# One batch's scaling, one down product, one turn and one residual placed elsewhere between two layers of a gated attention block

**Profiler page.** The page is one execution under the profiler, slowest core; times in us unless marked ns, Lnnn a source line. Parts: engine busy times, 40 slices in busy tenths (PEclk is TensorE's granted clock), DMA queues, the critical chain, the costliest instruction groups (busy, mean ns, idle before and its releaser), DMA issues. The chain is left out here.

```text
span 341.3 us, 4469 instructions
## 1 busy us (share of the span) xinstructions
PE 280.4 (82%) x1424; PEld 161.6 (47%) x1424; DVE 250.4 (73%) x538; ACT 192.5 (56%) x303; POOL 134.9 (40%) x274
## 2 busy tenths in 40 slices
PE   0989899899989779985007869899998998999994
PEld 0648544455434345331005757664654654444462
DVE  5699875887996388889988976986596693441834
ACT  1583366556476746769589731546555446665232
POOL 6669893760050411870000249821386207131100
PEclk9999999999999999997556999999999999999998
DMA  7840100020000000000000010220001000000004
GB/s 203 298 179 9 69 32 10 20 80 10 1 8 3 0 0 2 1 0 0 1 0 0 2 54 38 94 100 2 10 25 77 8 0 10 1 1 2 0 1 123
DMA packets 9687, 12.55 MB, mean 37 GB/s; under 512 B 896, under 2 KB 5376, under 8 KB 9664
## 3 DMA queue, kind: packets, MB, share of 16 engines
q1 hardware_dynamic: 9232, 11.80, 9.7%
q10 hardware_dynamic: 432, 0.47, 0.8%
HBM read 4.27 MB, written 1.05 MB: 16 GB/s over the span
## 5 line engine op out<-in xcount | busy, mean ns | idle before, releaser
L773 ACT ACTIVATE sb_pr<-ps_score 128x512 f32<-128x512 f32 (+1 forms) x148 | 82.3, 583 | 58.7 <-PE ps_score L986 49.2
L1334 DVE TENSOR_REDUCE sb_nm<-ps_top 128x3 f32<-128x462 f32 (+2 forms) x168 | 96.0, 626 | 26.0 <-PE ps_top L954 13.8
L954 PE MATMUL ps_top<-sb_Kd,sb_Q 128*128 128x462 f32 (+3 forms) x240 | 69.7, 349 | 4.4 <-DVE sb_nm L1334 3.1
L986 PE MATMUL ps_score<-sb_Q,sb_Kd 128*128 128x512 f32 x119 | 54.4, 467 | 1.3 <-ACT sb_pr L773 1.0
L954 PEld LDWEIGHTS ps_top<-sb_Kd,sb_Q 128*128 128x128 f32 x240 | 42.6, 188 | 17.9 <-DVE sb_nm L1334 12.8
L986 PEld LDWEIGHTS ps_score<-sb_Q,sb_Kd 128*128 128x128 f32 x119 | 22.2, 188 | 31.7 <-ACT sb_pr L773 23.5
L1018 PE MATMUL ps_pv<-sb_pr,sb_V 128*32 128x512 f32 x256 | 34.1, 605 | 0.0
L627 POOL TENSOR_SCALAR sb_var<-sb_mv 128x4 f32<-128x4 f32 x16 | 3.2, 198 | 75.1 <-DVE sb_mv L1297 74.7
L621 POOL TENSOR_SCALAR_AFFINE_SELECT sb_pr<-sb_pr 128x512 f32<-128x512 f32 x16 | 10.5, 659 | 46.4 <-ACT sb_pr L773 46.4
L1354 DVE STREAM_TRANSPOSE sb_oq<-ps_pv 128x512 f32<-128x512 f32 x16 | 10.8, 700 | 12.4 <-PE ps_pv L1018 12.3
L644 POOL TENSOR_SCALAR sb_xn<-sb_xr,sb_nmean,sb_rstd 128x128 f32<-128x128 f32 x44 | 19.1, 448 | 1.2
(11 more groups left out here) (180 smaller groups left out, 561.6 us busy)
## 6 DMA issues: line engine op xcount, KB each, us to landing
sb_Q<-sb_qh SPq DMA_DIRECT2D x16, 256.0 KB, 2.3
sb_Q<-sb_ql SPq DMA_DIRECT2D x8, 256.0 KB, 3.5
sb_xr<-x SPq DMA_DIRECT2D x4, 256.0 KB, 8.1
out<-sb_xr SPq DMA_DIRECT2D x4, 256.0 KB, 2.5
sb_wsb<-w SPq DMA_DIRECT2D x1, 704.0 KB, 9.4
sb_wf<-wffn SPq DMA_DIRECT2D x1, 576.0 KB, 9.5
sb_wkr<-wkr SPq DMA_DIRECT2D x2, 256.0 KB, 7.1
sb_Q<-sb_nmT SPq DMA_DIRECT2D x16, 32.0 KB
```

Source lines behind the costliest of these rows:

```text
L773: act.activation(pr[:, k % PRING, q0:T], score_bank(B * layer + b, t)[:, q0:T], ACT.Exp, scale=SCALE).then_inc(exp_r, 1)
L954: ins = pe.matmul(cols[:, c0:c1, :], Q4[n % 3][:, g, P * qt:P * qt + P], Kd[n % 3][:, g, j:j + c1 - c0, 0:keys], start=True, stop=not mask ...
L986: ins = pe.matmul(ps[:, :], Kd[n % 3][:, g, j, 0:P], Q4[n % 3][:, g, :], start=True, stop=True, skip_group_check=True)
L1334: dve.tensor_reduce(nm[:, :, :].rearrange("p t h -> p (t h)")[:, f0:f0 + heads], top[k % MRING][:, 0:keys * heads].rearrange("p (h k) -> p ...
```

**Starting point.**

| what | value |
|---|---|
| median of 3 runs | 343.27 us (342.67 to 345.92) |
| the profiled execution: its own time / its span | 343.27 us / 341.3 us |
| TensorE matmul busy | 280.4 us (82%) |
| VectorE busy | 250.4 us (73%) |
| ScalarE busy | 192.5 us (56%) |
| GpSimd busy | 134.9 us (40%) |

**Computes.**

```python
# layer 0, FFN: every act_qdq takes its scale from the largest value of all four batches
gate = act_qdq(gate * sig)
o = act_qdq(gate * up)                       # [4, 512, 384]
x = x + jnp.tanh(g_ffn[0]) * (o @ lpbq_dequant(w_down).T)
# layer 1, attention (16 heads of 8)
q = layernorm(x) @ Wq.T + bq
scores = jnp.einsum('bhtd,bhsd->bhts', q, k) / np.sqrt(D) + causal
attn = jax.nn.softmax(scores, axis=-1)
```

**Modification.**

- ScalarE's scaling of batch 3 (`product(3)`) goes to VectorE, as `scaled(3)`, right behind `last16(3)`.
- On TensorE, the four token groups of `down(2)` are parted: two ahead of the turn of batch 0, one between the turn and the projection of the query, one behind it. Then comes `down(3)`.
- The turn of batch 1 moves from ahead of the first maxima to behind slot 1 (three units in), and the residual of batch 3 on VectorE from ahead of them to slot 2.
- On VectorE, the low part of batch 0's query comes ahead of batch 1's statistics, and these come ahead of the residual of batch 2.
- On GpSimd, the clearing of `Q4[2]` moves ahead of batch 1's normalisation; the clearing of `Kd[2]` stays behind it.

```diff
+SECOND_TURN_AT = (1, -1, 1)
 SECOND_Q_AT = (1, -1, 3)
+LAST_RESIDUAL_AT = (1, -1, 2)
@@ GpSimd
+            def clear_middle():
+                pool.wait_ge(n3_r, B)
+                pool.wait_ge(xod_r, 2)
+                pool.wait_ge(xo_r, B - 2)
+                pool.memset(Q4[2][:, :, :].bitcast(F32), 0.0).then_inc(q4_clear, 1)
+
             def clear_late():
-                pool.wait_ge(n3_r, B)
-                pool.wait_ge(xod_r, 1)
-                pool.wait_ge(xo_r, B - 1)
-                pool.memset(Q4[2][:, :, :].bitcast(F32), 0.0).then_inc(q4_clear, 1)
                 pool.memset(Kd[2][:, :, :, :].bitcast(F32), 0.0).then_inc(kd_clear, 1)
...
+                if layer == 1:
+                    clear_middle()
                 normed("pre", layer, 1)
@@ ScalarE
                     copy_normed("pre", 1, 0)
                     copy_q(1, 0)
-                    product(3)
                     copy_normed("pre", 1, 1)
@@ TensorE
-            def down(c):
+            def down(c, first=0, last=TT):
-                pe.wait_ge(*((xo_r, c) if c > 0 else (xod_r, 1)))
-                for t in range(TT):
+                pe.wait_ge(*((xo_r, c) if 0 < c < B - 1 else (xod_r, 1 if c == 0 else 2)))
+                for t in range(first, last):
...
-                ins.then_inc(dmm, 1)
+                if last == TT:
+                    ins.then_inc(dmm, 1)
...
+                        if (layer, i, slot) == SECOND_TURN_AT:
+                            turn_normed("pre", layer, 1)
...
-                    for c in range(3):
-                        down(c)
+                    down(0)
+                    down(1)
+                    down(2, 0, 2)
                     turn_normed("pre", 1, 0)
+                    down(2, 2, 3)
                     project_q(1, 0)
+                    down(2, 3, 4)
                     down(3)
-                    turn_normed("pre", 1, 1)
@@ VectorE
+                def scaled(c):
+                    dve.wait_ge(n3_r, c + 1)
+                    dve.tensor_scalar(flat(gf, c), flat(n2abs, c), sc[:, 4, 1:2], None, ALU.mult).then_inc(xod_r, 1)
...
                 last16(3)
+                scaled(3)
+                q_low(1, 0)
                 norm_stats("pre", 1, 1)
                 ffn_residual(2)
-                q_low(1, 0)
-                norm("pre", 1, 1)
-                ffn_residual(3)
...
+                        if (layer, i, slot) == LAST_RESIDUAL_AT:
+                            ffn_residual(B - 1)
```

More of the change, by code:

```diff
@@ L1283, in scan_constants, with ffn_residual @@
                 ins.then_inc(c_r, 1)
+            def ffn_residual(c):
+                dve.wait_ge(dmm, c + 1)
+                xc = xr[:, TT * c:TT * c + TT, :].rearrange("p t c -> p (t c)")
+                dve.scalar_tensor_tensor(out=xc, in0=dbank[c][:, :], scalar=tg[:, 2:3], in1=xc,
+                                         op0=ALU.mult, op1=ALU.add).then_inc(x2_r, 1)
             def norm_stats(kind, layer, b):
@@ L1533, in ffn @@
                 last16(0)
-                dve.wait_ge(n3_r, 1)
-                dve.tensor_scalar(flat(gf, 0), flat(n2abs, 0), sc[:, 4, 1:2], None, ALU.mult).then_inc(xod_r, 1)
+                scaled(0)
                 last16(1)
```

**Forecast.** Where the layers meet, VectorE was taken as the limit from the first maxima on; 2.2 us won ahead of them, less 0.75 and some 0.3, leaves 1.2: 343.3 less 1.2 is 342.1 us, range 341.2 to 343.4 (8 in 10).

**Outcome.** About level: a run takes 0.46% less time than it did.

The changed kernel took 342.41 us (median of 19 runs, 341.68 to 343.77), the kernel before in the same series 343.58 us (19 runs, 342.53 to 347.27). The ratio of the two is 0.9954, 95% interval 0.9935 to 0.9974: faster by 0.5%. Five of the 19 runs of before lie at 345.9 us or more and none of the changed kernel's does, so the distance of the medians says less than the traces do. The profiled execution took 342.09 us with a span of 340.1 us.

What follows compares the result with a forecast made beforehand.

Steps and rivals of the forecast that it cites:

- The main cause: Ahead of the first maxima: VectorE idles 3.72 us for batch 3's down product, which hangs on ScalarE's scaling behind the query copy.
- The place for the scaling: On VectorE, the 1.02 us scaling falls into time in which VectorE waited for the query, ending near 201.3 us.
- The terms ahead of the maxima: Batch 0's turn starts about 0.5 us earlier, batch 3's product ends near 204.2, VectorE's first maximum comes 2.2 us earlier.
- The other side that the prediction feared: Batch 1's turn comes 2 to 3 us late, TensorE stops inside the maxima, batch 2's preparation slips: 344.5 us.
- The loss inside the maxima: Among the maxima: 0.75 us comes back as the moved residual, some 0.3 us as batch 1's turn holds TensorE.
- nothing later should give it back: After the maxima: the remaining 1.2 us is kept, since the next batches' preparation has slack.

**Why the prediction was right, and where it was not.**

The prediction was 342.1 us with a range of 341.2 to 343.4 and no change over 1%; 342.41 us was measured, for 343.58 before. That the forecast gain of 1.2 us and the measured 1.17 agree so closely is luck: inside the stage one term was too small, two losses behind it were missing, and part of the measured difference does not come from the stage at all.

**The main cause held.** The prediction said that VectorE idles 3.72 us for the down product of the last batch, because ScalarE scales that batch behind its copy of the query, and that the scaling fits into VectorE's own wait for the query. With the scaling alone handed to VectorE the wait for the down product fell to 0.62 us and the maxima of the first batch ended 1.54 us earlier, of the 1.95 us of the whole change. With one added wait that takes a later collision away (below), this handover alone brought the first exponential of layer 1 forward 1.54 us and the kernel to 0.9917 of the time before; the whole change with that wait brought 1.97 us. With everything but the handover the first exponential came 1.78 us later than before. So the handover is the main cause of what was gained, and without it the other parts cost time. The medians show less than that: the handover alone took 0.9959 of the time before and the whole change 0.9954, but the kernel before had more executions at a low clock: in those with a mean granted clock of 0.957 or more the handover alone took 343.3 us for 343.2 before, and the whole change 342.5 for 343.1.

**The place for the scaling was misread in part.** The trace of before has VectorE wait 0.38 us for the query, and the scaling took 1.02. The wait is 1.62 us once the low part of the query stands ahead of the second batch's statistics, as the change has it, and with the scaling in it 0.56 us are left. With the handover alone the scaling pushed that low part 0.59 us back; its DMA was issued only 0.05 us later, since the one ahead of it took until then.

**The terms ahead of the maxima held.** The turn of the first batch was to start 0.5 us earlier by the parted product; counted from the start of the first batch's last 16-bit product ("the mark" in what follows; nothing ahead of it was changed), it started 0.65 us earlier. The first maximum was to come 2.2 us earlier and came 2.42 us earlier. The product of the last batch was to end 16.8 us behind the mark and ended at 17.0. The other side that the prediction feared, a late turn of the second batch, stayed small: the turn came 0.65 us later. It did come in the kernel with everything but the handover, where GpSimd's clearing waited for ScalarE's scaling and VectorE idled 1.28 us inside the maxima.

**The loss inside the maxima was mis-sized.** Of the 2.2 us, 0.75 for the moved residual and 0.3 for a stop at the second batch's turn were to be lost, leaving 1.2. VectorE did do the residual there, in 0.74 us, and did idle 0.28 us for the turn. But before the change it had idled 0.50 us ahead of its seventh maximum, while TensorE projected the second query; that projection now began 0.23 us into the residual on VectorE, and the idle time was gone. The maxima ended 1.95 us earlier, not 1.2.

**The step that failed was "nothing later should give it back".** VectorE now came to the splitting of the maxima while GpSimd was in its subtraction for a later query. A subtraction of 0.39 us took 1.33 us, and the turn on TensorE was only 0.92 us earlier than before. That is a hindrance between the two engines and no matter of data: with one added wait, so that GpSimd begins afterwards, the same instruction took 0.26 us, the turn came 1.07 us and the first exponential of layer 1 1.91 us earlier than in the changed kernel, and the kernel took 341.27 us, 0.9878 of the time before (0.9838 to 0.9917), instead of 342.41 us and 0.9954. At a granted clock of 0.957 or more that is 341.2 us for 343.2 before. The Trainium skill says, in "SBUF — State Buffer" under "Who interferes with whom", that a VectorE instruction with two SBUF inputs contends with a GpSimd instruction that reads SBUF. It calls the contention an exclusive lock on the port pair that the two engines share, and says that issue order decides which of them blocks. The trace agrees: both operations read two SBUF tiles, GpSimd's began 0.01 us earlier and kept its 1.26 us, and VectorE's ended 0.08 us behind it. I had looked at what the next batches' preparation waits for, and not at which pair of operations would come to lie side by side.

**A second loss was not foreseen at all.** In both profiles of the changed kernel TensorE's clock fell to half for 3.4 us, 1.1 to 1.4 us after a wait in which TensorE had idled 2.25 us. From the copy of the turned maxima to the first exponential it took 5.27 us, for 4.41 in the profile with more filling matmuls, whose clock stayed up. In these two profiles everything from the mark on is then worth 0.06 to 0.07 us against before; what they are faster by lies ahead of the mark, where the instructions are the same and where they had 3.4 us less at half clock. Over the whole way to the first exponential both kernels had 27.3 us at half clock, and the changed one was 1.17 us ahead in one profile and 1.00 us in the other.

**What stays open:** why the time ahead of the mark differs, 186.3 to 189.1 us in eight profiles, between kernels that are the same there. It goes with the time at half clock ahead of the mark: 186.3 to 187.2 us with 23.9 us of it, 187.4 to 188.3 with 27.3, 187.9 with 30.7 and 189.1 with 34.1. Open too is how much of the median's 1.17 us is the stage: a profile without the later stretch (the changed kernel with more filling matmuls) puts the stage at 0.89 us, and the medians of executions with a granted clock of 0.957 or more put the whole at some 0.7. The rest may be that executions of before more often had a low clock (15 of 45 at 0.95 or less beside the experiments, against 1 of 31 of the changed kernel); whether the change does that is not shown. Whether idle time of TensorE brings the later stretch is open too: 2.25 us of it went with the stretch three times and 2.27 us went without it once. The rival is where the clock's steps happened to lie: in the three profiles with the stretch the clock had come back to full 2.3 to 2.6 us ahead of the mark, in the other five 0.8 to 2.0 us ahead. No run parts the two.

**What to carry to other kernels.**

Look for an engine whose queue makes a short operation stand behind one that waits for something else, and for the engine that idles on it: that operation can be had for little on an engine that is waiting anyway. When a change brings one engine forward and leaves another where it was, list which operations will now run side by side on VectorE and GpSimd, since a small one on the critical path can be held for the whole of a large one off it; one wait that orders the two brought the next stage 1.9 us forward here, 1.07 us of it by the subtraction itself and the rest in a profile in which TensorE's clock did not fall. And count a stage's times from the last instruction that the change leaves alone: the whole span carried over a microsecond from ahead of it.

**What the runs showed of the hardware.**

- Two operations with two SBUF inputs each, 64 columns on VectorE and 512 on GpSimd, begun 0.01 us apart: 1.33 to 1.34 us on VectorE in five profiles, against 0.26 us alone in two; GpSimd's kept 1.26 to 1.28 us in all. Beside a GpSimd operation of 0.45 us that had begun 0.15 us before, VectorE's took 0.39 us (the kernel before).
- A VectorE conversion of 64 columns with one SBUF input ended 0.06 to 0.07 us after the GpSimd operation that ran when it began, in all eight profiles, and took 0.32 to 0.43 us.
- The half-clock stretches behind the mark were 3.41 us long in all three profiles that had one (the changed kernel twice, and the kernel with everything but the handover), and each of these had 23.9 us at half clock ahead of the mark. The kernel before also had a stretch of 23.9 us there, but with another of 3.4 us ahead of it; the other four had 27.3 to 34.1 us in all ahead of the mark, and none behind.
- From the mark on, two profiles of one kernel agreed within 0.01 us over some 148 us (147.81 and 147.82 us to the last exponential).
